# Two-layer attention and gated-expert kernel: four reorderings around the layer-0 head loop

**Profiler page.** How to read it: one execution, slowest core, us unless ns; L and a number is a source line. 1 busy time by engine, 2 the same in 40 slices (tenths; PEclk the granted TensorE clock), 3 DMA queues, 4 the chain that set the end, 5 groups by cost and what they waited for, 6 DMA issues and landing times. The chain is left out here.

```text
span 119.3 us, 2599 instructions; the slowest of 8 cores (115.1 to 119.3 us)
## 1 busy us (share of the span) xinstructions
PE 97.4 (82%) x890; PEld 58.0 (49%) x890; DVE 62.4 (52%) x219; ACT 58.0 (49%) x136; POOL 45.3 (38%) x76
## 2 busy tenths in 40 slices
PE   6989979788999679529998698997999966989050
PEld 2334544263548447222567485374677554475040
DVE  0069758355175245251337506376706391699973
ACT  4013488273576654703463864447375253732720
POOL 8226800994994044022044221244434160202740
PEclk9999999999999999995999999999999999968985
DMA  3893058998999999899989886968890000000001
GB/s 61 222 300 116 8 198 151 394 377 247 257 322 272 293 243 299 211 322 213 275 212 341 255 228 246 280 191 273 263 290 14 0 0 5 0 0 0 0 0 47
DMA packets 13503, 22.15 MB, mean 186 GB/s; under 512 B 1329, under 2 KB 4913, under 8 KB 13490
## 3 DMA queue, kind: packets, MB, share of 16 engines
q1 hardware_dynamic: 8594, 12.11, 39.9%
q10 hardware_dynamic: 4896, 9.88, 22.8%
HBM read 12.42 MB, written 9.57 MB: 184 GB/s over the span
## 5 line engine op out<-in xcount | busy, mean ns | idle before, releaser
L400 POOL TENSOR_SCALAR s_sb<-s_sb,s_max 128x512 f32<-128x512 f32 x32 | 22.1, 694 | 43.1 <-DVE s_max L774 42.4
L774 DVE CUSTOM_DVE_ANT_0 s_sb<-ps,bd 128x512 f32<-128x512 f32 x32 | 21.8, 687 | 29.7 <-PE ps L1109 21.5
L521 ACT ACTIVATE prob<-ps 128x512 f32<-128x512 f32 x32 | 17.4, 595 | 16.1 <-PE ps L1127 16.1
L1127 PE MATMUL ps<-wa,s_sb 128*128 128x128 f32 x128 | 17.5, 280 | 6.6 <-DVE raw_sb L723 6.6
L501 ACT ACTIVATE raw_sb<-ps 128x512 f32<-128x512 f32 x32 | 17.4, 596 | 7.2 <-PE ps L1076 7.2
L1109 PE MATMUL ps<-keys,qu 32*128 32x512 f32 x64 | 18.7, 637 | 1.9 <-DVE qu L710 1.0
L1127 PEld LDWEIGHTS ps<-wa,s_sb 128*128 128x128 f32 x128 | 13.9, 141 | 10.1 <-DVE raw_sb L723 8.3
L1076 PE MATMUL ps<-rp,qv 32*128 32x512 f32 x64 | 18.0, 640 | 0.0
L1083 PEld LDWEIGHTS ps<-rp,qv 32*128 32x128 f32 x64 | 5.8, 184 | 9.9 <-ACT prob L521 5.4
L1141 PE MATMUL ps<-prob,v_ext 128*32 128x128 f32 x256 | 8.6, 276 | 0.7 <-ACT prob L521 0.7
L1037 PE MATMUL ps<-xnT,spaced 128*32 128x512 f32 x64 | 9.1, 697 | 0.0
(11 more groups left out here) (143 smaller groups left out, 143.7 us busy)
## 6 DMA issues: line engine op xcount, KB each, us to landing
windows<-raw_sb ACTq DMA_DIRECT2D x32, 288.0 KB, 5.5
bd<-windows SPq DMA_DIRECT2D x32, 256.0 KB, 5.7
wb<-pack_b SPq DMA_DIRECT2D x7, 188.0 KB, 6.8
x<-x_all SPq DMA_DIRECT2D x4, 256.0 KB, 8.1
wi<-w_int SPq DMA_DIRECT2D x1, 576.0 KB, 8.1
wave<-waves ACTq DMA_DIRECT2D x1, 288.0 KB, 5.2
wa<-pack_a SPq DMA_DIRECT2D x1, 262.0 KB, 6.3
xo<-x_own SPq DMA_DIRECT2D x1, 192.0 KB, 5.0
```

The costliest lines, as they stand in the source:

```text
L400: pool.tensor_scalar(s_sb[:, u % S_RING, :], s_sb[:, u % S_RING, :], -1.0, s_max[:, u % (2 * S_RING):u % (2 * S_RING) + 1], ALU.mult, ALU. ...
L521: act.activation(prob_t(u), B(TURN[u % 2]).rearrange("p (c q) -> p c q", c=CHUNKS), ACT.Exp, scale=SCALE).then_inc(S["exped"], 1)
L774: dve.tensor_tensor_reduce(s_sb[:, u % S_RING, :], B(SCORE[u % 2]), bd_room(u), -1.0, BIG, ALU.add, ALU.min, s_max[:, u % (2 * S_RING):u % ...
L1127: ins = pe.transpose(B(TURN[u % 2])[:, i * P:(i + 1) * P], s_sb[:, u % S_RING, i * P:(i + 1) * P], ident)
```

**Starting point.**

| what | value |
|---|---|
| time, median of 3 runs | 121.82 us (121.57 to 124.47) |
| the profiled execution: its time, its span | 121.11 us, 119.3 us |
| spans of the 8 cores in it | 115.1 to 119.3 us |
| busy: PE, PE weight loads, DVE, ACT, POOL | 97.4, 58.0, 62.4, 58.0, 45.3 us |
| windows stored, windows loaded | 32 of 288 KB, 32 of 256 KB |
| weight pack of layer 1, integer weights | 7 parts of 188 KB, 1 of 576 KB |

**Task.**

```python
xn = layernorm(x)
q, k, v, rp = heads(xn @ Wq.T), heads(xn @ Wk.T), heads(xn @ Wv.T), heads(sines @ Wr.T)   # 16 heads of 8
AC = einsum('bhid,bhjd->bhij', q + u_bias, k)
BD = rel_shift(einsum('bhid,hjd->bhij', q + v_bias, rp))
s  = softmax((AC + BD) / sqrt(8)) @ v
h  = silu(xn @ w_gate.T / 127) * (xn @ w_up.T / 127)          # hidden 384
x  = x + s * silu(h @ w_down.T / 127)

xn = layernorm(x)
q, k, v = split(xn @ Wqkv.T + bqkv)                           # over the 4 batch entries of a position
s  = (softmax(q @ k.T / sqrt(8)) @ v) @ Wproj.T + bproj
o  = sum over the top 2 experts of p_e * (xn @ Wi[e] @ Wo[e])
x  = x + s * silu(o)
```

**Change tried.** DVE copies the end columns ahead of the first addition of a phase. The second and third gate products (and their `gate_tanh` on ACT) stand ahead of the transposes of their phase. The weight pack is loaded in two parts, one before the first window pair and one between the first two, with the integer weights ahead of both; the loop's seven parts are gone. `values` of phases 5 and 7 follow the transposes, as in phase 9 before; the last `turn_out` in the loop follows the last transposes. `make_qu(1)` goes ahead of `make_v(1)`, and `ffn_out` goes one phase later.

```diff
-B_PARTS = 7
+B_PARTS = 2
...
+            sp.dma_start(wi[:, :], w_int).then_inc(in_int, 16)
+            load_weights(0)
             load_pair(0)
-            sp.dma_start(wi[:, :], w_int).then_inc(in_int, 16)
+            load_weights(1)
             load_pair(1)
...
                     load_pair(k + LOAD_AHEAD)
-                if 1 <= k <= B_PARTS:
-                    load_weights(k - 1)
...
-                if k == STEP_GATE[0]:
-                    gate_tanh(0)
+                if k in STEP_GATE:
+                    gate_tanh(STEP_GATE.index(k))
...
-                add_scores(2 * k)
                 if k + AHEAD < PHASES:
                     ends_out(k + AHEAD)
+                add_scores(2 * k)
                 add_scores(2 * k + 1)
...
-                if k == STEP_DOWN:
+                if k == STEP_DOWN + 1:
                     ffn_out()
...
                     make_v(0)
-                    make_v(1)
                     pe.wait_ge(S["ends_out"], AHEAD + 1)
                     make_qu(1)
+                    make_v(1)
...
-                if k >= 3 and k % 2 == 1 and k != STEP_V3:
+                if k >= 3 and k % 2 == 1 and k not in VALUES_LAST:
                     values((k - 3) // 2)
-                if k >= 4 and k % 2 == 0:
+                if k >= 4 and k % 2 == 0 and k != PHASES:
                     turn_out((k - 4) // 2)
...
+                if k == STEP_GATE[1]:
+                    pe.wait_ge(S["xT_out"], 4)
+                    gate_up(1)
+                if k == STEP_GATE[2]:
+                    pe.wait_ge(S["k_out"], 3)
+                    gate_up(2)
...
-                if k == STEP_GATE[1]:
-                    pe.wait_ge(S["xT_out"], 4)
-                    gate_up(1)
-                if k == STEP_GATE[2]:
-                    pe.wait_ge(S["k_out"], 3)
-                    gate_up(2)
...
-                if k == STEP_V3:
+                if k == PHASES:
+                    turn_out((k - 4) // 2)
+                if k in VALUES_LAST:
                     values((k - 3) // 2)
...
+VALUES_LAST = (5, 7, 9)
```

More of the change, by code:

```diff
@@ L626, in _ @@
                     xT_out(2)
-                if k == STEP_GATE[1]:
-                    gate_tanh(1)
-                if k == STEP_GATE[2]:
-                    gate_tanh(2)
                 if k == STEP_K[1][2]:
```

**After the run.** The kernel now needs 3.6% less time.

| | before | after |
|---|---|---|
| median of the first comparison | 121.89 us (121.57 to 124.47, 4 runs) | 118.69 us (117.33 to 119.84, 4 runs) |
| ratio, 95% interval | | 0.9643 (0.9599 to 0.9686) |
| the profiled execution: its time, its span | 121.11 us, 119.3 us | 119.84 us, 117.9 us |
| spans of the 8 cores in it | 115.1 to 119.3 us | 110.3 to 117.9 us |
| second comparison, a later set: medians | 122.33 us (13 runs) | 119.76 us (6 runs) |

What follows compares the result with a forecast made beforehand. Window transfers were taken to bound the loop's first half. Copy waits 6.6, slow clock 1.45 and query copies 1.0 us gave at most 9.0; less some 3.5, 5.5 us off 121.8 gave 116.3 us, range 113.5 to 119.3.

Steps and rivals of the forecast that it cites:

- The window transfers bound the first half of the loop: Loop, 50 to 60 us: DMA engines 97% busy at 268 GB/s, PE busy only 6.96 us of 10.
- Taking 1.35 MB out of the loop is worth 5.0 us of transfer, and most of the copy waits go with it: Weight pack leaves the loop: 5.0 us of transfer at 268 GB/s; windows land earlier, most of 6.6 us copy waits on path.
- Half of the pack fits into the idle DMA of the prologue, and the second part takes the place of the integer weights: About half the pack fits at 10 to 20 us, DMA 42% busy; second part replaces similarly large integer weights between window pairs.
- Moving the copy alone would only move the wait for a window to the next scores: DVE's end-column copy moved alone: the window wait goes to the next scores, with some products done meanwhile; no size given.
- The clock's 1.45 us come back: PE's sixteen key products in the loop took 3.37 us at lower clock, 1.92 us otherwise; 1.45 us counted as gain.
- The wait for the query copies, 1.0 us, goes: 1.0 us of waiting for the query copies, counted in the gain of at most 9.0 us.
- `ffn_out` one phase later can hold the keys: `ffn_out` one phase later can hold the keys behind it; one reason for some 3.5 us taken off the gain.
- The other side: both weight parts crowd the first windows and the loop starts 2.5 us late: Weight parts crowd first window transfers; loop starts 2.5 us late, its waits stay: 124.3 us; chance of slower 0.04.

**Why the prediction was right, and where its steps missed.**

The prediction was 116.3 us, in a range of 113.5 to 119.3 us. The time came out at 118.69 us in the median, with a ratio to before of 0.9643; a second comparison gave 0.9779. The direction and the range hold; not every step does. The number is in part luck: of 5.5 us of gain (4.5%) the prediction gave nearly all to the transfers and none to the earlier copy by itself. The transfers alone measured 1.1%, the copy alone 1.2% and 2.1%.

The main cause: DVE's copy of the end columns ahead of the additions and the weight transfers moved out of the loop carry the whole gain together; beside them the moved products add nothing that can be measured. A kernel with these two parts alone took 0.9787 (0.9718 to 0.9856) of the kernel before, the whole change 0.9779 (0.9714 to 0.9843) in the same set. The copy alone gave 0.9885 (0.9794 to 0.9976) and, on another chip, 0.9791 (0.9703 to 0.9878); the transfers alone gave 0.9895 (0.9803 to 0.9986). What got shorter is the loop over the heads, from the first scores to the last transposes: in the mean of the cores of one profiled execution it took 73.8 us before, 69.5 us with the two parts and 70.2 us with the whole change in the same set. How the two parts share this is open: in single profiled executions it took 73.2 us with the transfers alone and 73.5 and 72.6 us with the copy alone, as if both were needed, while the times are near a plain sum.

- *The window transfers bound the first half of the loop.* Borne out by the waits. Before, the DMA was 97% busy from 26 to 60 us in the mean of the cores, at 274 GB/s. The two waits of PE on DVE in the loop, transposes for the copy and scores for the addition, fell from 6.0 us to 3.2 us a core. With the weight parts put back into the loop and the rest of the change kept, they were 6.7 us again.
- *Taking 1.35 MB out of the loop is worth 5.0 us of transfer, and most of the copy waits go with it.* The transfers were mis-sized. Moved alone, they gave 1.1% or 1.3 us, with the copy waits at 3.2 us a core instead of 5.0. With transfers and copy together the DMA is still 91% busy from 26 to 60 us at 277 GB/s; that the windows' own traffic still sets much of the pace fits this, but no run separates it.
- *Half of the pack fits into the idle DMA of the prologue, and the second part takes the place of the integer weights.* It fits: the DMA's share from 10 to 20 us rose from 0.40 to 0.75 in the mean of the cores. What the sum had no term for is that this holds up the prologue, into which the integer weights (576 KB) moved as well. ACT issues the first two window stores there, from 14 us on, while these transfers are in flight (on one core issued at 5.3 and 8.0 us, with 9.7 and some 8.8 us to landing). The two issues took 0.82 us on all 32 cores of the four profiled executions without the moved transfers, and 1.10 us in the mean, up to 2.11 us, on the 48 cores of the six with them and nothing filled in. ACT normalizes the second batch entry behind these issues, PE idles for it, and on some cores the granted clock falls to 0.50, and is back at 1.00 only after 24 us. From 20 to 24 us it was under 0.6 on 17 of these 48 cores, and on 1 of the 32; 16 of the 17 are among the 28 of the 48 cores on which the two issues took 1.0 us or more. In the two profiled executions with transfers and copy alone, the three such cores of each began their first scores 3.0 and 3.7 us later than the other five, and ended the loop 1.4 and 3.0 us later. Four warm-up products in that idle time removed the slow clock there on all eight cores of one execution, and the median went from 118.86 to 116.94 us on one chip. So a part of the gain was given back there. How much is not settled: the two have no interval against each other, and in the execution with the warm-up products the loop began 1.3 us earlier but took 71.1 us instead of 68.3, with six of eight cores at a granted clock of 0.94 from 30 to 60 us instead of none.
- *Moving the copy alone would only move the wait for a window to the next scores.* This step failed in its time. The wait did move: from 5.0 us at the transposes and 0.9 us at the scores to 0.8 and 5.7 us. But the copy alone took 1.2% off on one chip and 2.1% on another, no less than the transfers alone. How that gain is made up is not settled. PE has its transposes done before it waits, which is 1.1 us of work for a phase, a work that the prediction names only as "some products" and gives no time. The profiled executions with and without the copy come from different sets, in which the kernel before alone differs by up to 2.3 us.
- *The clock's 1.45 us come back.* Right where it was read: the sixteen key products that took 3.37 us at the lower clock took 1.92 us on the slowest core after. But the same loss came back elsewhere, in the prologue, and on two of eight cores in the loop (granted clock 0.94 from 30 to 60 us; four of eight before).
- *The wait for the query copies, 1.0 us, goes.* Only in part: it went to 0.6 us a core in the mean, and on the slowest core it was 1.5 us, as the addition that stands ahead of the copies in DVE's program waited for its window.
- *`ffn_out` one phase later can hold the keys.* Right: a new wait of 0.9 us on the cores. Beside it the moved products took 0.9 us from the waits of the last output transposes (1.3 to 0.4 us); taken together the time did not change, 0.9787 of before without the moved products and 0.9779 with them.
- *The other side: both weight parts crowd the first windows and the loop starts 2.5 us late.* The late start came, but mostly by another way. With the two parts the first scores began at 24.2 and 23.9 us in the mean of the cores instead of 22.3, above all on the cores with the slow clock. The waits did not stay: 2.5 and 2.3 us a core on DVE, from 6.0. On one core a window store issued at 21 us, beside the second weight part, took 10.4 us, and the scores behind it waited 3.8 us; that the part made it slow is not shown. None of this outweighed the gain.

**What to carry to other kernels.**

Put a copy that others wait for ahead of an operation that waits for a transfer on the same engine: it costs one edit, and here, alone, it took 1.2% and 2.1% off, no less than the 1.1% for taking 1.35 MB out of a loop in which the DMA was 97% busy. Transfers moved into an idle DMA stretch are not free if a short chain of waits runs beside it, above all one in which an engine issues transfers of its own; look at the idle times and the granted clock of that stretch on all cores, not on the slowest of one execution. Where eight cores are timed by the slowest, judge a part by the mean span too: with the transfers added to the copy the mean span fell by 0.8 us (114.6 to 113.8 us) and the median time stayed (118.82 and 118.86 us).

**What the runs showed of the hardware.**

An idle time of TensorE of 1.0 to 2.1 us between busy stretches was followed by the lower granted clock on some cores and not on others. In the kernel with transfers and copy, 1.12, 1.29 and 1.64 us were followed by 0.50 from 20 to 24 us. In the kernel with the transfers alone, a core with 1.60 us kept 1.00. In the four profiled executions without the moved transfers, one core with 1.05 us fell to 0.50 and eight cores with 1.04 to 1.06 us kept 1.00.

The time that ACT took to issue the first two window stores was not the same in all kernels: 0.82 us on 32 of 32 cores without the moved transfers, and up to 2.11 us with a load of 576 KB and one of 658 KB that SP had issued before. Why it grew is not shown.

The effect of the same change differed from set to set: 0.9643 (0.9599 to 0.9686) in the first comparison and 0.9779 (0.9714 to 0.9843) in the second. The kernel before itself had medians from 121.34 to 123.67 us on three chips.
